# Three message-passing layers on a graph: in the first group of layers 1 and 2 the own columns are activated, split and multiplied ahead of the gathered rows' turns

**Trace summary.** The page is one execution under the profiler, slowest core; times in us unless marked ns, Lnnn a source line. Parts: engine busy times, 40 slices in busy tenths (PEclk is TensorE's granted clock), DMA queues, the critical chain, the costliest instruction groups (busy, mean ns, idle before and its releaser), DMA issues. The chain is left out here.

```text
span 2163.9 us, 31741 instructions
## 1 busy us (share of the span) xinstructions
PE 1882.9 (87%) x9262; PEld 1352.7 (63%) x9297; DVE 1765.0 (82%) x4900; ACT 1558.5 (72%) x3187; POOL 981.9 (45%) x1003
## 2 busy tenths in 40 slices
PE   1279999999969999999799999978888899998874
PEld 0168787778757888888578888844444444444443
DVE  7868898889868999999699999977777777777743
ACT  0045565556547999999689999958888888888874
POOL 0167777777734444444176666502222222222156
PEclk9989999999988999999899999989999999999998
DMA  1187888877865888888566666669999999999993
GB/s 33 48 322 271 283 280 279 289 276 272 287 230 196 273 271 264 267 272 268 191 218 233 230 228 233 208 229 415 416 413 418 417 408 416 407 403 402 411 336 117
DMA packets 213327, 618.42 MB, mean 286 GB/s; under 512 B 31652, under 2 KB 91413, under 8 KB 212772
## 3 DMA queue, kind: packets, MB, share of 16 engines
q1 hardware_dynamic: 166116, 490.78, 60.7%
q0 software_dynamic: 47040, 125.62, 17.5%
HBM read 335.59 MB, written 283.58 MB: 286 GB/s over the span
## 5 line engine op out<-in xcount | busy, mean ns | idle before, releaser
L462 POOL DMA_INDIRECT fresh<-agg_rows,gat_pos x392 | 398.7, 1017 | 389.2 <-issue 251.9
L713 PE MATMUL v_ps<-x_high,w_high 128*128 128x512 f32 x1176 | 483.6, 411 | 2.0 <-DVE x_low L1037 2.0
L1289 PE MATMUL sum_ps<-xb,ident 128*128 128x512 f32 (+1 forms) x784 | 409.9, 604 | 68.0 <-ACT xb L1386 40.4
L715 PE MATMUL v_ps<-x_high,w_low 128*128 128x512 f32 x1176 | 463.3, 394 | 0.0
L714 PE MATMUL v_ps<-x_low,w_high 128*128 128x512 f32 x1176 | 462.7, 393 | 0.0
L1049 DVE TENSOR_TENSOR_SCAN top<-mask,top,v_ps 128x512 f32<-128x512 bf16 x294 | 376.1, 1280 | 78.7 <-PE v_ps L715 69.0
L1386 ACT ACTIVATE xb<-sum_ps,shiftb,rstdb 128x256 f32<-128x256 f32 (+1 forms) x784 | 371.9, 569 | 60.1 <-DVE shiftb L1362 60.1
L1268 POOL DMA_INDIRECT out_dram<-slot,put_src x168 | 165.7, 986 | 540.9 <-ACT slot L1386 260.6
L1289 PEld LDWEIGHTS sum_ps<-xb,ident 128*128 128x128 f32 (+1 forms) x784 | 139.9, 190 | 222.1 <-issue 110.8
L1348 DVE BATCH_NORM_STATS2 bstatsb<-sum_ps 128x6 f32<-128x256 f32 (+1 forms) x784 | 272.2, 416 | 3.8 <-remote 2.6
L1037 DVE TENSOR_TENSOR x_low<-x_full,x_high 128x1024 fp32r<-128x1024 f32 x196 | 238.9, 1219 | 23.8 <-ACT x_high L554 20.4
(11 more groups left out here) (198 smaller groups left out, 2861.7 us busy)
## 6 DMA issues: line engine op xcount, KB each, us to landing
xb<-in_x_dram SPq DMA_DIRECT2D x130, 768.0 KB, 10.3
out_dram<-xb SPq DMA_DIRECT2D x130, 768.0 KB, 10.4
agg_cols<-agg SPq DMA_DIRECT2D x147, 512.0 KB, 3.6
agg_rows<-rows SPq DMA_DIRECT2D x98, 512.0 KB, 5.2
own<-agg_cols SPq DMA_DIRECT2D x98, 512.0 KB, 4.0
own_rows<-own SPq DMA_DIRECT2D x49, 512.0 KB, 6.7
own_f<-agg_cols SPq DMA_DIRECT2D x49, 512.0 KB, 10.0
slot<-own_rows SPq DMA_DIRECT2D x42, 512.0 KB, 10.6
```

What stands on the lines that cost most here:

```text
L462: nc.gpsimd.indirect_dma_start(to[:, g % FILLS, j, :], None, from_[:, :], bass.IndirectOffsetOnAxis(ap=places[:, t:t + 1], axis=0)).then_i ...
L713: nc.tensor.matmul(to[:, :], w_high[:, s, k, out_m], x_high[:, b, s, k, :], start=(start and k == 0), stop=False)
L715: ins = nc.tensor.matmul(to[:, :], w_low[:, s, k, out_m], x_high[:, b, s, k, :], start=False, stop=((one and s == 1 or not one and s == 0) ...
L1289: nc.tensor.matmul(to, ident[0:np_, 0:np_], xb[0:np_, n % NX, q:q + 2, :].rearrange("p r d -> p (r d)"), start=True, stop=False)
```

**Old kernel.**

| what | value |
|---|---|
| time, median of 3 runs | 2165.71 us (2164.63 to 2168.05) |
| profiled execution, its own time | 2165.64 us |
| its span | 2163.9 us |
| busy: PE (TensorE), DVE (VectorE), ACT (ScalarE), POOL (GpSimd) | 87%, 82%, 72%, 45% |
| mean granted TensorE clock | 0.971 of full speed |
| landing of an own-column load (`own<-agg_cols`), median | 4.0 us |
| one subtraction to `x_low` on DVE, L1037 | 1.22 us |
| one cast of own columns to `x_high` on DVE, L1043 | 0.69 us |
| starts of neighbouring 512-column products at full granted clock, 668 to 670 us | 0.23 us apart |
| turn of a group (eight matmuls, L694) at full granted clock | 1.04 us |

**Reference program.**

```python
# x: 100000 x 256; src, dst: 25000 edges; thetas, phis: 3 x 256 x 256
h = x
for l in range(3):
    xi, xj = h[src], h[dst]
    e = relu((xj - xi) @ thetas[l].T + xi @ phis[l].T)
    agg = segment_max(e, src, num_segments=N); agg = where(agg < -1e30, 0, agg)
    mu, var = agg.mean(0), agg.var(0)
    h = relu((agg - mu) * rsqrt(var + 1e-5) * gammas[l] + betas[l])
return layernorm(x + h)          # over the 256 columns, eps 1e-5
```

**Change tried.** For group 0 of layers 1 and 2 alone, ScalarE activates the own columns first and the gathered ones after them; VectorE casts and subtracts the own part first; TensorE multiplies the own part (`own_products(0)`) before the turn of the first gathered group. The conditions that stood before the first `y_ps` product move to the first `z_ps` product, with one more for the split weights. All later groups keep their order.

```diff
@@ ScalarE @@
+                    def columns(g):
+                        b = g % 2
+                        if g:
+                            activate_gathered(g)
                         if more and g >= 3:
                             keep_rows(g - 3)
...
                             ins = nc.scalar.activation(x_full[:, b, 1, k, :], own_k[:, k * GE:(k + 1) * GE], ACT.Relu, bias=bn_b[:, k:k + 1], scale=bn_a[:, k:k + 1])
                         ins.then_inc(i_full[layer], 1)
+                        if g == 0:
+                            activate_gathered(g)
                         act.wait_ge(j_full[layer], g + 1)
                         nc.scalar.copy(x_high[:, b, 0, :, :], x_full[:, b, 0, :, :]).then_inc(j_high[layer], 1)
@@ TensorE @@
+                    def own_products(g):
+                        b = g % 2
                         pe.wait_ge(i_ready[layer], g + 1)
                         pe.wait_ge(*pen_in_of(layer, g))
+                        if g == 0:
+                            pe.wait_ge(w_ev, 4 * layer + 4)
+                            pe.wait_ge(scanned[layer - 1], 2 * NG)
+                            pe.wait_ge(sum_ready[layer - 1], 2 * NG)
                         if layer == 1 and g == 0:
                             pe.wait_ge(pos_picked, 3 * 2 * IN_1)
                         for m in range(KD):
...
+                    def products(g):
+                        b = g % 2
+                        pe.wait_ge(j_ready[layer], g + 1)
+                        for m in range(KD):
+                            if g:
+                                pe.wait_ge(scanned[layer], 2 * g - 1 + m)
+                            product(y_ps[m], b, 0, m, True).then_inc(v_ready[layer], 1)
...
+                        if g:
+                            own_products(g)
...
                     else:
+                        own_products(0)
                         for g in range(2):
                             turn_j(g)
@@ VectorE @@
                     def lows(g):
                         b = g % 2
-                        low(g, 0)
+                        if g:
+                            low(g, 0)
                         dve.wait_ge(i_full[layer], g + 1)
                         nc.vector.tensor_copy(x_high[:, b, 1, :, :], x_full[:, b, 1, :, :]).then_inc(i_high[layer], 1)
                         low(g, 1)
+                        if g == 0:
+                            low(g, 0)
```

More of the change, by code:

```diff
@@ L535, in keep_rows, with activate_gathered @@
                         nc.scalar.copy(rows[:, g % 2, :, :], row_ps[:, :, :]).then_inc(row_ready[layer], 1)
-                    def columns(g):
+                    def activate_gathered(g):
                         b = g % 2
@@ L727, in both_products @@
                         product(sum_bank(g, m), b, 1, m, False).then_inc(v_ready[0], 1)
+                    def own_products(g):
+                        b = g % 2
+                        pe.wait_ge(i_ready[layer], g + 1)
+                        pe.wait_ge(*pen_in_of(layer, g))
+                        if g == 0:
+                            pe.wait_ge(w_ev, 4 * layer + 4)
+                            pe.wait_ge(scanned[layer - 1], 2 * NG)
+                            pe.wait_ge(sum_ready[layer - 1], 2 * NG)
+                        if layer == 1 and g == 0:
+                            pe.wait_ge(pos_picked, 3 * 2 * IN_1)
+                        for m in range(KD):
+                            if g:
+                                pe.wait_ge(sum_ready[layer], 2 * g - 1 + m)
+                            product(z_ps[m], b, 1, m, True)
+                            nc.tensor.matmul(z_ps[m][:, :], ones_r[:, :], pen[:, b, :], start=False, stop=True).then_inc(z_ready[layer], 1)
                     def products(g):
@@ L734, in products @@
                                 pe.wait_ge(scanned[layer], 2 * g - 1 + m)
-                            elif m == 0:
-                                pe.wait_ge(scanned[layer - 1], 2 * NG)
-                                pe.wait_ge(sum_ready[layer - 1], 2 * NG)
                             product(y_ps[m], b, 0, m, True).then_inc(v_ready[layer], 1)
```

**Forecast.** The prediction took two seams to decide, with TensorE idle or at the lower clock and a serial chain to the first product. Layer 1 +3.1 and layer 2 -1.6 gave +1.5 us: 2167.2 us, range 2162.0 to 2172.0.

**Outcome.** New time over old: 1.0026, so close to no change.

| what | before | after |
|---|---|---|
| time, median of 20 runs each | 2165.74 us (2162.36 to 2169.06) | 2170.41 us (2168.08 to 2175.52) |
| ratio after/before, 95% interval | | 1.0026 (1.0019 to 1.0032) |
| profiled execution: its time, its span | 2165.64 us, 2163.9 us | 2168.08 us, 2166.3 us |
| busy PE, DVE, ACT, POOL | 87%, 82%, 72%, 45% | 87%, 81%, 72%, 45% |

What follows compares the result with a forecast made beforehand.

Steps and rivals of the forecast that it cites:

- the outcome that was given 0.71: Whole kernel: time counts as the same as before, chance 0.71, against 0.10 for faster and 0.19 for slower.
- Both terms of the sum: At the starts of layers 1 and 2: layer 1 loses about 3.1 us, layer 2 wins about 1.6 us.
- the first gathered product 6.3 us later: Start of layer 1: the turn waits behind the own products, so the first gathered product moves from 657.81 to 664.1 us.
- 3.2 us given back: Layer 1, behind the first gathered product: fourteen own products at 0.23 us each no longer follow, returning 3.2 us.
- 1.6 us won: Layer 2: first gathered product at 1086.0 instead of 1086.63; up to 3.8 us won, VectorE passing on only about 1.6.
- The strongest way to the slower side: Layers 1 and 2: VectorE follows the later gathered product, layer 1 passes on all 6.3, layer 2 wins nothing; 2172.0 us.

**Why the kernel became slower, and where the prediction held.**

**The main cause.** In layer 1 the own products of the first group depend on VectorE, which is busy with position picks to the end of the seam and has to cast and subtract behind them. The change put TensorE's first turn, the transposition of the first gathered rows, behind these products. That turn waited for nothing that VectorE still had to do and had begun 1.4 us before the picks ended; now it began 7.5 us after them, and with it everything that depends on the gathered rows. Layer 1, counted from the end of the picks to the copy of the next weights, took 416.8 us instead of 411.6. With the change in layer 1 alone it took 416.4; with nothing but the first turn put back ahead of the own products, 412.2, and the whole kernel took 0.9996 (0.9988 to 1.0005) of the time before. So 4.2 of 4.8 us are the place of that turn.

**The prediction said +1.5 us, 2167.2, within 0.2%; it was 2170.41, +4.7, a ratio of 1.0026 (1.0019 to 1.0032).** The direction and both mechanisms held (layer 1 loses, layer 2 wins, a shift at the seam runs through to the layer's end), and the time lies inside 2162 to 2172. As a quarter of a per cent it counts as the same, the outcome that was given 0.71, but the slowdown is clear of noise and three times the forecast one. Both terms of the sum were mis-sized, and to the same side.

- *Layer 1: the first gathered product 6.3 us later.* It was 6.6 (5.8 before and 12.4 after, counted from the end of the picks), and its parts came as forecast: own products 2.1 us after the picks (forecast 1.9), 5.4 us long (5.3), turn and chain 4.9 (4.8). This step held.
- *Of that, 3.2 us given back, because fourteen own products no longer follow.* This is the term that was mis-sized: 1.4 came back (6.6 less the 5.2 by which the layer grew). By the second group's first gathered product 3.0 were back, but in the second group the granted clock fell again (0.85 in the 11.5 us behind the first gathered product, with products 0.43 us apart in place of 0.23), and that cost 1.6. The prediction took everything behind the own products at the full clock. With products put into TensorE's idle times there, of 1.6, 1.2 and 2.1 us, the clock stayed at 1.00 and layer 1 took 415.2 us, so that the whole 3.0 stayed. The Trainium skill, page "TensorE: Matmul & The Clock Gate", section "HAM oscillation — how this bites in real kernels", describes a kernel in which TensorE waits for data after each burst of matmuls and begins every next burst at the low clock. The trace agrees only in that the clock fell behind idle times: the waits of that kernel are longer than any here, and in layer 2 the clock stayed at 1.00 after idle times of up to 1.63 us.
- *That the 3.0 came so near to the 3.2 is luck.* The prediction left out two terms that cancelled: the first group's gathered products, which before ran mostly at the low clock, found it already risen (2.9 us instead of 4.9), and TensorE then stood idle for 2.07 us until VectorE had split the second group's gathered rows.
- *Layer 2: 1.6 us won.* It won 0.7 here and 1.4 with the change in layer 2 alone. The first gathered product wasn't 0.6 us earlier but 1.7 later: the own columns were in place 4.9 us after their load was issued, not 4.0, and the fourteen own products took 6.1 us, all at the low clock, not 5.3. With the change in layer 2 alone they took 5.2, and the first gathered product came 0.7 us sooner than here, by as much as the two wins differ. What came back behind them was 2.4 (1.7 later at the first product, 0.7 sooner at the end); for the 1.6 that VectorE would pass on, the prediction gave no working.
- *The strongest way to the slower side: VectorE's scans and splits follow the later gathered product, layer 1 passes on all 6.3, layer 2 wins nothing, 2172.* The truth lay between: 5.2 of 6.6 passed on, 0.7 won. The wait for VectorE's split is the 2.07 us above; the higher clock made up for it.
- *That the order of activation and split might itself cost* wasn't forecast and isn't so: with ScalarE and VectorE in the new order and TensorE in the old one, layer 1 took 408.9 us, 2.7 less than before, by trace; the kernel's time, 0.9991 (0.9979 to 1.0003), can't confirm a gain.

What stays open is why the clock fell again, and why where it did. It fell in the second group's gathered products in the changed kernel (after idle times of 1.63, 1.18 and 2.07 us) and with the turn put back ahead (after 2.08 alone), and in the first group's with the change in layer 1 alone (after 1.63 and 1.18); in layer 2 it stayed up after 1.63, 1.22 and 1.62. The 0.6 us that layer 1 still lost with the turn ahead are within the 1.6 of its low stretch: without it, by an estimate from these traces, layer 1 would have been about 1.0 us shorter than before.

**What to carry to other kernels.**

Work that is moved ahead to fill an engine's idle time must be free of waits that the work behind it doesn't have: each engine worked through its program in order here (the ready turn waited out fourteen products, and ScalarE stood idle for 12.26 us until it came), so independent work that is ready, in this case one turn of 2 us, belongs in front of work that waits for a busy neighbour. When a seam of TensorE is planned, allow for the clock on both sides: it may fall again where the new order leaves idle time between short bursts (1.6 us here), and the place at which it rises moved a layer's length by up to 1.1 us between traces of the same order. And where a change acts on a few microseconds of a long kernel, count from an event that both traces share, stage by stage: stages of unchanged code differed here by as much as the change was worth.

**What the runs showed of the hardware that was not expected.**

- The granted clock of TensorE fell a second time, though it had risen only in the own products and no idle time since was longer than 2.1 us: 0.85 over 11.5 us in the changed kernel and with layer 1 alone, 1.00 over 9.9 us with the idle time filled. It fell in all three traces with own products ahead and idle time left in layer 1, and in neither of the two with own products ahead in layer 2, where idle times of up to 1.63 us were left.
- The place of the clock's first rise differs between executions: at the start of layer 2 in its old order, 4 to 9 gathered products ran at the low clock, and the layer's length followed, 359.8 to 361.0 us. Behind that start the layers repeated within 0.03 us in seven traces.
- Untouched stages scattered between traces: the sort and layer 0 ended at 646.9 to 652.0 us, and the output stage took 740.2 to 744.9.
